# Source one-hots of a graph network's first pass: a comparison of two tensors in place of one with a per-partition scalar

### Which function is being tuned?

```python
# layer 0; the other layers gather, transform and sum in the same way
A = edge_emb[edge_type].reshape(-1, MSG_DIM, HID_DIM)
h_src = features[edge_src]
msg = jnp.einsum('emh,eh->em', A, h_src)
m = jax.ops.segment_sum(msg, edge_dst, num_segments=n_nodes)
gi = m @ w_ih.T + b_ih
gh = features @ w_hh.T + b_hh
...
x = _layernorm(x + _L0_gnn_ref(...), axis=-1)
x = _layernorm(x + _L1_gnn_ref(...), axis=-1)
x = _layernorm(x + _L2_gnn_ref(...), axis=-1)
x = _layernorm(x + _L3_gnn_ref(...), axis=-1)
```

### What does the change do?

The three comparisons of a block take their second operand as a tensor: the per-partition number (f32), read again for each of the 2,048 elements through a broadcast view, in place of a per-partition scalar. Keys, result and number of operations stay.

```diff
--- before.py
+++ after.py
@@ -1565,9 +1565,9 @@
                 dve.wait_ge(k_b[h], t * 16 + 16)
                 dve.sem_inc(s_turn["dve"], 1)
                 for j in range(3):
-                    i = V.tensor_scalar(hot_src[h].rearrange("p (c j e) -> p c j e", c=CX, j=3)[:, :, j, :],
-                                        keys_b[h].rearrange("p (c e) -> p c e", e=P), part_i[:, j:j + 1], None,
-                                        ALU.is_equal, saturate=False)
+                    i = V.tensor_tensor(hot_src[h].rearrange("p (c j e) -> p c j e", c=CX, j=3)[:, :, j, :],
+                                        keys_b[h].rearrange("p (c e) -> p c e", e=P),
+                                        part_i[:, j:j + 1].unsqueeze(2).broadcast_to([P, CX, P]), ALU.is_equal, saturate=False)
                 i.then_inc(k_hot, 1)
 
             def extra(t, h, first, final):
```

### Where does the old version spend its time?

One profiled execution on the slowest core, in us unless ns is written; L12 is line 12 of the kernel. 1 busy time (PEld: TensorE's weight loads), 2 busy tenths in 40 slices (PEclk: granted clock), 3 DMA queues, 4 the chain that ended last, 5 costly groups with the idle time before them and its releaser, 6 DMA issues.

```text
span 4459.7 us, 92238 instructions
## 1 busy us (share of the span) xinstructions
PE 3581.7 (80%) x33723; PEld 2952.2 (66%) x33723; DVE 2753.6 (62%) x4359; ACT 699.9 (16%) x1305; POOL 2494.0 (56%) x2285
## 2 busy tenths in 40 slices
PE   5878777588888488888557998985989895779987
PEld 4777776577777377777456887875878785334443
DVE  5777776699999779999855555543555553221112
ACT  1222222000000000000012333331333332000000
POOL 3888887577777577777635555555555555000000
PEclk9888887599999699999768999996999997879979
DMA  2343343132232123232121222222222224744445
GB/s 81 112 121 111 113 117 99 30 78 79 75 81 76 27 74 80 76 81 75 34 63 56 82 81 87 77 74 52 77 86 82 83 84 152 277 182 173 176 162 212
DMA packets 223334, 438.90 MB, mean 98 GB/s; under 512 B 77434, under 2 KB 156990, under 8 KB 223240
## 3 DMA queue, kind: packets, MB, share of 16 engines
q1 hardware_dynamic: 127813, 413.58, 27.0%
q0 software_dynamic: 73152, 21.24, 4.6%
q10 hardware_dynamic: 22275, 2.77, 0.4%
HBM read 302.34 MB, written 134.90 MB: 98 GB/s over the span
## 4 chain that ended last, share of the span: by engine, by line
PE 45%; POOL 22%; issue 14%; DVE 13%; DMA 3%; DVEq 1%; SPq 1%; ACT 1%; POOLq 0%; ACTq 0%
POOL rows L659 19%; PE ps L926 14%; PE ps L1109 10%; PE ps L941 8%; PE ps L981 4%; POOL ends L684 3%; PE ps L971 2%; DVE tmp L1234 2%; DVE msg L1258 2%; PE ps L863 2%; PE ps L920 2%; DVE msg L1265 2%; DVE hot_src L1568 1%; PE ps L1091 1%; DMA rows<-table,slot 1%
## 5 line engine op out<-in xcount | busy, mean ns | idle before, releaser
L659 POOL DMA_INDIRECT rows<-tableR,slot x1156 | 1372.7, 1187 | 837.6 <-DVE slot L1194 359.2
L926 PE MATMUL ps<-x,hot_src 125*128 125x128 bf16 (+1 forms) x17748 | 1485.8, 240 | 0.0
L926 PEld LDWEIGHTS ps<-x,hot_src 125*128 125x128 fp8e4 x17748 | 1339.1, 104 | 36.8
L659 POOL DMA_INDIRECT rows<-table,slot x952 | 910.1, 956 | 363.9 <-issue 299.1
L1210 DVE TENSOR_REDUCE rows<-ps 128x32 f32<-128x288 f32 (+1 forms) x816 | 421.3, 517 | 781.2 <-PE ps L926 768.9
L997 PE MATMUL ps<-wn,attr 97*128 97x256 bf16 x4896 | 619.7, 278 | 174.8 <-DVE prod L1258 153.9
L920 PE MATMUL ps<-away,code 128*128 128x144 bf16 x1972 | 485.3, 246 | 218.0 <-DVE hot_src L1568 132.8
L997 PEld LDWEIGHTS ps<-wn,attr 97*128 97x128 bf16 x4896 | 468.3, 99 | 274.1 <-issue 211.2
L1109 PE MATMUL ps<-wide,xs 125*48 125x480 bf16 (+2 forms) x1500 | 458.1, 465 | 74.9 <-DVEq L1731 74.9
L941 PE MATMUL ps<-tmp 128*128 128x125 bf16 x1440 | 383.6, 401 | 114.0 <-DVE tmp L1234 114.0
L920 PEld LDWEIGHTS ps<-away,code 128*128 128x128 fp8e4 x1972 | 220.7, 112 | 269.4 <-issue 229.7
(11 more groups left out here) (299 smaller groups left out, 3501.3 us busy)
## 6 DMA issues: line engine op xcount, KB each, us to landing
wide<-adj SPq DMA_DIRECT2D x45, 3000.0 KB, 10.3
hot_src<-hots SPq DMA_DIRECT2D x68, 624.0 KB
attr<-hiddens SPq DMA_DIRECT2D x68, 576.0 KB
sums<-flat SPq DMA_DIRECT2D x170, 192.0 KB, 1.9
hot_src<-hots SPq DMA_DIRECT2D x68, 480.0 KB
hots<-hot_src SPq DMA_DIRECT2D x34, 768.0 KB, 3.7
adj<-attr SPq DMA_DIRECT2D x30, 750.0 KB, 3.3
adj<-ends SPq DMA_DIRECT2D x30, 750.0 KB, 3.2
```

What stands on the lines that cost most here:

```text
L659: pool.indirect_dma_start(out=rows[h][:, c, 0:p.width], out_offset=None, in_=p.table[:, :], in_offset=bass.IndirectOffsetOnAxis(ap=slot[h] ...
L926: i = nc.tensor.matmul(o[:, c, :, q0:q0 + qn], hot_src[h][0:PN, at:at + P], x3[:, d, j, :, q0:q0 + qn], start=False, stop=(j == 2 and d == ...
```

### What were the times without the change?

| what | value |
|---|---|
| time, median of 3 runs | 4468.01 us (4467.26 to 4468.28) |
| the profiled execution | 4461.45 us, span 4459.7 us |
| mean granted TensorE clock | 0.885 of full speed |
| busy share of the span | PE 80%, PE weight load 66%, VectorE 62%, GpSimd 56%, ScalarE 16% |
| the one-hot line (L1568) | 102 operations, first and last start at 67.3 and 742.3 us |

### What was expected?

Pass 0 was taken as bound by the VectorE and TensorE loop and GpSimd's gathers, tied. The loop's 102 us gave 4570 us, the gathers' 143 us gave 4610; the forecast was 4600 us, between 4553 and 4630.

### Faster or slower?

The edit cost 2.4% of the run time.

| | kernel before | changed kernel |
|---|---|---|
| median of four runs | 4468.15 us (4467.26 to 4476.81) | 4577.72 us (4570.81 to 4588.56) |
| ratio to before, 95% interval | 1 | 1.0243 [1.0218, 1.0268] |
| span of the profiled execution | 4459.7 us | 4569.1 us |
| start of the first and of the last one-hot operation | 67.3 and 742.3 us | 67.5 and 851.1 us |
| start of the scan behind pass 0 (L1601) | 780.79 us | 885.61 us |

The change makes the kernel 2.4% slower. The last one-hot operation starts 108.8 us later and the scan behind pass 0 starts 104.8 us later, against a span that is 109.4 us longer, so nearly all of the time is lost in pass 0.

What follows compares the result with a forecast made beforehand.

Steps and rivals of the forecast that it cites:

- The new comparison takes about 2.3 us: Pass 0, VectorE: a two-stream comparison over 2048 elements, at 1.14 ns an element, takes about 2.3 us instead of 1.27.
- The 3.0 us lie in the loop of VectorE and TensorE: Pass 0: longer comparisons add some 3.0 us a block to this loop, 34 x 3.0 = 102 us.
- Comparisons of two streams hold gathers as long as they follow one another: Pass 0, GpSimd: one more gather falls behind the comparisons; gathers need 4.2 us more a block, 143 us in all.
- the likeliest case: Whole kernel: forecast of 4600 us, between 4553 and 4630; slower 0.96.
- the loop alone: Pass 0: if gathers get through between comparisons, only the VectorE and TensorE loop counts, 4555 to 4570 us.
- the two cases, 4570 and 4610 us: Whole kernel: 4570 us if only the VectorE and TensorE loop grows, 4610 us if held gathers set pass 0.

### Why was the prediction right about the direction and wrong about the gathers?

**Main cause.** Pass 0 goes at the pace of a loop: VectorE builds the one-hots of the next block, TensorE stands still until they are there and picks, VectorE takes the maxima, scans, and builds again. A comparison of two tensors over 2048 elements takes 2280 ns where the one with a per-partition scalar took 1274, so the three in a row take 6.67 us instead of 3.65, and those 3.0 us lie in the loop in each of 34 blocks, 103 us of the 109.6 measured. VectorE has no idle time between the comparisons and the first maximum, so its own chain grows by them. What shows that it is the length: three further comparisons of the old kind, which bring the row to 6.5 us without a second stream, cost 94.6 of the 109.6 us (4562.84 us against 4577.72 for the change and 4468 before).

- *The new comparison takes about 2.3 us.* It was worked out from a two-stream row of the kernel before, 1752 ns for 1536 elements, and measured 2280. The Trainium skill, page "VectorE: DVE Perf Modes", section "The perf-mode tier table", gives 2293 ns for a two-tensor operation in fp32 over 2048 elements, at one element a cycle, and 1227 for one with a scalar at the doubled rate. That column is the nearest one, as the keys here are f16, the number f32 and the result fp8. By it the change lost the doubled rate, and the trace agrees, with 2280 and 1274 ns.
- *The 3.0 us lie in the loop of VectorE and TensorE.* Right: from the start of the comparisons to the first maximum a block took 9.97 us before and 12.99 after.
- *Comparisons of two streams hold gathers as long as they follow one another, and the gathers then need 4.2 us more a block.* This step failed; it put the likeliest case at 4600 us, 22 us above the median, and the 4555 to 4570 us written down for the loop alone were nearer. The changed kernel let a gather through behind every comparison, in about 1.9 us each; the gathers of pass 0 were busy 524.6 us instead of 583.1, and GpSimd waited 160.3 us for VectorE. The step was read off one gather of 4.23 us that outlasted three two-stream operations; with two of the three comparisons changed, a gather at the same place took 1.69 us. Halving the gathers of the kernel before left its time as it was (4467.65 us) and shortened the pass by only 8.4 us. That the result fell between the two cases, 4570 and 4610 us, owes nothing to this step.
- *What the prediction left out: TensorE's clock.* TensorE stands idle for the comparisons, and the granted clock is 0.50 (1.2 GHz) when it comes back. In the changed kernel the full level returned 5.8 us after the first pick instead of 4.8, and the second maximum came 0.4 us a block later. The length of the standstill alone does not decide that: with only the last comparison changed TensorE stood still for 4.96 us instead of 3.69, and the full level was back 2.7 us after the first pick. With matmuls of zeros in the standstill the changed kernel held the clock at 0.97 and took 4535.29 us, 42 us less. So part of what was lost with the comparisons could be won back on another engine.

Why the kernel before gave so little room: it had two limits close together, the loop at the lower clock (20.4 to 20.5 us a block through the middle of the pass) and the gathers under the old comparisons (20.6 us a block by busy time and issue gaps). Keeping the clock up there, with matmuls of zeros in each standstill, took the loop to 19.6 us for nine blocks, then VectorE waited for gathers and the total stayed (4473.01 us). The change moved one limit to 23.9 us and relieved the other. Over the pass the comparisons add 103 us and VectorE's idle time ahead of the maxima 13.6 (138.8 to 152.4 us), and the idle time ahead of the copy that waits for the gathers gives back 10.0 (17.9 to 7.9 us): 106 us in all, where pass 0 ended 104.8 us later in the traces. Another 4.6 us came behind pass 0 and were not traced to a step. The last two terms were not in the forecast, and it is luck that they nearly cancel.

The same microsecond had three prices: the time rose by 8 us with the last comparison changed, by 40 more with the first two changed in its place, and by 62 more with all three. Two waits make most of the difference. The idle time ahead of the copy fell to 6.2 us with one comparison changed and stood at 7.9 with all, so that it gives back only once; the idle time ahead of the maxima was 138.8 us with none, then 126.6, 134.2 and 152.4.

What stays open: why a gather was held for 4.2 us or longer in nearly every block behind three scalar comparisons in a row (33 such gathers in the kernel before), and none behind two comparisons of two tensors and a scalar one; and why the full clock came back sooner with one comparison changed. The first can matter little to the time, as halving the gathers did not change the total.

### What carries over to other kernels?

Price an operation by the nearest row of the same kind of operands, and ask which engine stands still for it: here three times 1.0 us a block on VectorE were paid in full, because VectorE had no idle time behind them and TensorE waited for them in every block. Before a second effect on another engine is added to the sum, look whether that engine has time to spare at the new, longer pace; GpSimd had. A standstill of TensorE costs more than its length where the work behind it runs at half the clock, and a limit that is relieved shows only once no other lies just behind it.

### What did the runs show of the hardware?

- A gather that GpSimd started under a comparison of two tensors took about 1.9 us instead of 0.94; it ended 0.8 us after that comparison (started at 417.79 under one that ran from 416.63 for 2.28 us, ended at 419.72). The Trainium skill, page "SBUF — State Buffer", section "Who interferes with whom", says that a VectorE operation with two SBUF inputs contends with a GpSimd instruction that reads SBUF, and that the port pair they share is an exclusive lock. If the lock is free again when one comparison ends, a gather loses at most the rest of that comparison; the trace of the changed kernel agrees, with 1.90 to 1.93 us in the block shown, while the 4.23 us in the kernel before outlasted three such operations.
- Matmuls of zeros of 49 x 64, 170 in each block's standstill, kept the granted clock of the changed kernel at 0.97 from 100 to 730 us, where it was 0.79 without them.
